# A graph layer's distances taken out of the message product, its neighbour product moved, its set-up interleaved

**Profile.** How to read it: one execution, slowest core, us unless ns; L and a number is a source line. 1 busy time by engine, 2 the same in 40 slices (tenths; PEclk the granted TensorE clock), 3 DMA queues, 4 the chain that set the end, 5 groups by cost and what they waited for, 6 DMA issues and landing times.

```text
span 979.2 us, 20028 instructions
## 1 busy us (share of the span) xinstructions
PE 900.2 (92%) x6067; PEld 787.6 (80%) x6067; DVE 689.2 (70%) x2243; ACT 464.4 (47%) x906; POOL 633.1 (65%) x706
## 2 busy tenths in 40 slices
PE   3799999999999999999999999999999999859980
PEld 3788888888888888888888888888888888647760
DVE  6266777777777877777777777877777777857430
ACT  3344444444444455555555555555555555324440
POOL 5545555555555555777777667777677775757774
PEclk9899999999999999999999999999999999955995
DMA  4114111111110011111111111111111111344310
GB/s 128 33 33 78 33 33 34 33 32 32 32 33 22 15 44 43 53 52 53 52 54 55 54 54 54 54 52 40 39 45 52 51 42 52 111 134 101 90 50 11
DMA packets 80443, 50.64 MB, mean 52 GB/s; under 512 B 15553, under 2 KB 76215, under 8 KB 80259
## 3 DMA queue, kind: packets, MB, share of 16 engines
q1 hardware_dynamic: 61426, 31.06, 11.9%
q0 software_dynamic: 9344, 16.69, 5.0%
q10 hardware_dynamic: 9618, 2.22, 1.3%
HBM read 30.92 MB, written 21.10 MB: 53 GB/s over the span
## 4 chain that ended last, share of the span: by engine, by line
PE 37%; POOL 22%; issue 18%; DVE 11%; ACT 7%; DMA 2%; ACTq 1%; SPq 1%; POOLq 0%; DVEq 0%
PE psum L1381 10%; PE psum L1383 8%; PE psum L1382 8%; POOL out L621 4%; PE psum L1391 4%; POOL sorted_rows L602 4%; DVE work L1291 4%; POOL h_lo L661 3%; POOL work L666 3%; PE psum L1410 2%; PE psum L1421 2%; POOL xn L537 2%; POOL rstd L534 2%; PE psum L1479 2%; POOL att L673 2%
## 5 line engine op out<-in xcount | busy, mean ns | idle before, releaser
L1381 PE MATMUL psum<-h_hi,wt_hi 128*128 128x256 f32 x832 | 249.0, 299 | 0.0
L1383 PE MATMUL psum<-h_hi,wt_lo 128*128 128x256 f32 x832 | 238.6, 287 | 0.0
L1382 PE MATMUL psum<-h_lo,wt_hi 128*128 128x256 f32 x832 | 238.2, 286 | 0.0
L621 POOL DMA_INDIRECT out<-t_out,ids x156 | 158.5, 1016 | 61.0 <-issue 52.4
L1381 PEld LDWEIGHTS psum<-h_hi,wt_hi 128*128 128x128 f32 x832 | 158.1, 190 | 6.1 <-issue 3.8
L1383 PEld LDWEIGHTS psum<-h_hi,wt_lo 128*128 128x128 f32 x832 | 157.8, 190 | 0.0
L1382 PEld LDWEIGHTS psum<-h_lo,wt_hi 128*128 128x128 f32 x832 | 157.6, 189 | 0.0
L602 POOL DMA_INDIRECT sorted_rows<-row,slot x124 | 124.2, 1002 | 39.1 <-issue 35.5
L656 POOL TENSOR_TENSOR h_lo<-h,h_hi 128x256 fp32r<-128x256 f32 x32 | 23.4, 732 | 150.1 <-ACT h_hi L820 150.1
L741 ACT ACTIVATE t_hid<-psum,t_w 32x128 f32<-32x128 f32 x156 | 43.2, 346 | 75.5 <-PE psum L1410 70.8
L1381 PE MATMUL psum<-xnT_hi,wt_hi 128*128 128x512 f32 (+1 forms) x160 | 68.8, 430 | 5.2 <-POOL xnT_lo L648 2.8
(11 more groups left out here) (237 smaller groups left out, 2292.4 us busy)
## 6 DMA issues: line engine op xcount, KB each, us to landing
rows_in<-sorted_rows SPq DMA_DIRECT2D x156, 66.0 KB, 2.0
x_nat<-in_x SPq DMA_DIRECT2D x32, 256.0 KB, 3.3
adj_nat<-in_adj SPq DMA_DIRECT2D x32, 256.0 KB, 2.9
out<-t_out,ids POOLq DMA_INDIRECT x156
sorted_rows<-row,slot POOLq DMA_INDIRECT x124, 2.3
sorted_rows<-fill_row ACTq DMA_DIRECT2D x17, 66.0 KB, 1.6
work<-in_L_gnn_conv_w SPq DMA_DIRECT2D x1, 1088.0 KB
sorted_rows<-fill_row SPq DMA_DIRECT2D x16, 66.0 KB
```

The costliest lines, as they stand in the source:

```text
L621: pool.indirect_dma_start(out=out_rows[:, :], out_offset=bass.IndirectOffsetOnAxis(ap=ids[:, n.par, t:t + 1].bitcast(u32), axis=0), in_=t_ ...
L1381: pe.matmul(dst, wh, hi, start=start, stop=False)
L1382: pe.matmul(dst, wh, lo, start=False, stop=False)
L1383: return pe.matmul(dst, wl, hi, start=False, stop=stop)
```

**Old kernel.**

- time, median of 3 runs: 979.95 us (978.63 to 980.6)
- the profiled execution's own time, span: 980.99 us, 979.2 us
- busy: PE, DVE, ACT, POOL: 900.2, 689.2, 464.4, 633.1 us
- PE busy from 400 to 800 us, granted clock: 396.94 us, 1.00
- starts of the mask product in that stretch: 16, from 405.8 to 799.3 us, 26.2 us apart
- PE waits longest for: the last weight load (L1373), 12.0 us, once
- first half-tap starts: 34.57 us

**Reference program.**

```
# GNN over 128 graphs of 128 nodes, D = 128; x layer-normalised first
h      = relu(bn1(conv1(xT)));  x_conv = relu(bn2(conv2_17taps(h)) + xT).T
s      = x @ w_se.T + b_se                      # three columns
dist   = sq[:, :, None] + sq[:, None, :] - 2 * s @ s.T     # sq = sum(s * s)
A      = exp(-dist) * adj
msg    = relu(x @ w_msg.T + b_msg)
x_nmp  = A @ msg
gi, gh = concat(x_conv, x_nmp) @ w_ih.T + b_ih,  x @ w_hh.T + b_hh
r, z   = sigmoid(gi_r + gh_r), sigmoid(gi_z + gh_z)
n      = tanh(gi_n + r * gh_n)
x      = x_in + (1 - z) * n + z * x
# then 32 experts, top 1: x + relu(relu(ln(x) @ W1[e] + b1[e]) @ W2[e] + b2[e])
```

**Modification.** The three columns of s join the message matrix, so one product gives message and s. From s (and its squares) a table (the pair table) of 32 columns per graph, split in high and low parts, is built for both sides; two transposes turn the tables, and one product of 512 columns with a block-diagonal right side gives the distances of four graphs. This happens in step q itself, between half-taps; the neighbour product stands after the fifteenth half-tap, and the mask product on GpSimd behind the normalising of quad q+1. The message product stands between the first and second gate. ScalarE's order and the loads and turnings of the set-up are changed as well.

```diff
-BN_VECTORS, BIASES, SMALL_ONES = 8, 6, 5
+BN_VECTORS, BIASES, SMALL_ONES = 8, 6, 2
...
-BANKS = (5, 6, 9, 4, 2, 3, 0, 1, 7, 8)
-
-WEIGHT_BANK = (0, 1, 2, 3, 4, 5, 6, 5, 6, 7)
+WEIGHT_ORDER = (5, 6, 9, 4, 7, 8, 0, 1, 2, 3)
+WEIGHT_BANK = (5, 6, 4, 1, 4, 5, 6, 0, 1, 7)
...
-SE_COL = W_SMALL * 128
-SE_ROWS = 67
-WT_COLS = SE_COL + SE_ROWS
+WT_COLS = W_SMALL * 128
+SE = 3
+MSG_COLS = D + SE
+PAIR_ROWS = 32
+AWAY = 4 * PAIR_ROWS
...
-        dist_l = sb("dist_l", [SE_ROWS, 2, TOK])
-        dist_r = sb("dist_r", [SE_ROWS, 2, TOK])
-        msg = sb("msg", [128, 2, TOK])
+        pairs = sb("pairs", [128, 2 * AWAY + 36], f32r)
+        pair_l = sb("pair_l", [128, NODES], f32r)
+        pair_r = sb("pair_r", [128, TOK], f32r)
+        msg = sb("msg", [128, 2, QG, MSG_COLS + SE])
...
+        def pair_rows(first, end, gap=None):
+
+            n = AWAY if gap is None else 2 * gap
+            ap = pairs[:, first:first + n]
+            if gap is None:
+                return ap.rearrange("p (g r) -> p g r", g=QG)[:, :, 0:end - first]
+            return ap.rearrange("p (s c) -> p s c", s=2)[:, :, 0:AWAY].rearrange(
+                "p s (g r) -> p s g r", g=QG)[:, :, :, 0:end - first]
+
+        def both(ap, width):
+
+            return ap.rearrange("p (s g) c -> p s g c", s=1).to_broadcast([128, 2, QG, width])
...
-            sp.dma_start(c2_raw, a["L0_gnn_conv2_w"].rearrange("o i k -> o (i k)")).then_inc(w_loaded, 16)
-            sp.dma_start(c1_raw, a["L0_gnn_conv1_w"].rearrange("o i k -> o (i k)")).then_inc(w_loaded, 16)
...
-            sp.wait_ge(zeroed, 1)
-            for r in (0, 32, 64):
-                sp.dma_start(se_raw[r:r + 3, :], a["L0_gnn_w_se"]).then_inc(w_loaded, 16)
+            sp.dma_start(c1_raw, a["L0_gnn_conv1_w"].rearrange("o i k -> o (i k)")).then_inc(w_loaded, 16)
+
+            sp.dma_start(se_raw, a["L0_gnn_w_se"]).then_inc(w_loaded, 16)
+            sp.dma_start(c2_raw, a["L0_gnn_conv2_w"].rearrange("o i k -> o (i k)")).then_inc(c2_loaded, 16)
+            load_adj(Quad(0))
+            load_x(Quad(1))
...
                     rstd_and_normalize(front)
+                if q.exists():
+
+                    wait_quad(pool, exp_ok, q)
+                    wait_quad(pool, adjT_ok, q)
+                    wait_quad(pool, nmp_done, old)
+                    pool.tensor_tensor(att[:, q.par, :], work[:, E_, :], adjT[:, q.par, :], ALU.mult
+                                       ).then_inc(att_ok, 1)
                 if is_sorted(old):
 
                     if old.n == 0 and old.it is None:
-                        pool.wait_ge(filled, 16)
-                    scatter_rows(old)
+                        pool.wait_ge(ended, 16)
+                    scatter_rows(old, range(0, 2))
                 if back.exists() and q.exists():
                     end_norm(back)
+                if is_sorted(old):
+                    scatter_rows(old, range(2, QG))
...
-                if front.exists():
-
-                    wait_quad(pool, exp_ok, front)
-                    wait_quad(pool, adjT_ok, front)
-                    wait_quad(pool, nmp_done, front + (-2))
-                    pool.tensor_tensor(att[:, p, :], work[:, E_, :], adjT[:, p, :], ALU.mult
-                                       ).then_inc(att_ok, 1)
...
+                    if q.n == -1:
+                        high_weights(5, 6)
...
-                    wait_quad(act, se_done, front)
-                    wait_quad(act, dist_done, front + (-2))
-                    act.activation(dist_r[0:3, p, :], bank[3][0:3, :], ACT.Identity, bias=bse[0:3, :])
-                    act.activation(dist_r[32:35, p, :], bank[3][32:35, :], ACT.Square, bias=bse[32:35, :])
-                    act.activation(dist_l[64:67, p, :], bank[3][64:67, :], ACT.Square, bias=bse[64:67, :]
-                                   ).then_inc(se_sq, 1)
...
                     wait_quad(act, gate_r, q)
                     act.activation(work[:, TR, :], bank[4], ACT.Tanh, bias=vec[:, V_HR:V_HR + 1],
                                    scale=0.5).then_inc(tr_ok, 1)
+                if front.exists():
+                    wait_quad(act, less_ok, front)
+                    act.activation(h1_hi[:, p, 0:2, :, :], h1_less[:], ACT.Copy).then_inc(less_hi_ok, 1)
+                    a_raw, x_raw = msg[:, p, :, D:MSG_COLS], msg[:, p, :, D:MSG_COLS + SE]
+                    wait_quad(act, msg_sum, front)
+                    act.activation(msg[:, p, :, MSG_COLS:MSG_COLS + SE], a_raw, ACT.Square).then_inc(se_sq, 1)
+                    wait_quad(act, pairs_turned, front + (-1))
+                    act.activation(pair_rows(12, 12 + SE), a_raw, ACT.Copy)
+                    act.activation(pair_rows(AWAY, AWAY + SE), a_raw, ACT.Copy)
+                    act.activation(pair_rows(AWAY + 6, AWAY + 6 + SE), a_raw, ACT.Copy)
+                    wait_quad(act, se_sq, front)
+                    act.activation(pair_rows(0, 2 * SE, AWAY + 18), both(x_raw, 2 * SE), ACT.Copy).then_inc(pairs_hi, 1)
+                if q.exists():
                     wait_quad(act, gate_z, q)
                     wait_quad(act, gru_e, q + (-1))
                     act.activation(work[:, TZ, :], bank[5], ACT.Tanh, bias=vec[:, V_HZ:V_HZ + 1],
                                    scale=0.5).then_inc(tz_ok, 1)
                 if q.n == QUADS - 1 and q.it is None:
                     some_ends(0)
-                if front.exists():
-                    wait_quad(act, less_ok, front)
-                    act.activation(h1_hi[:, p, 0:2, :, :], h1_less[:], ACT.Copy).then_inc(less_hi_ok, 1)
...
+                    wait_quad(act, pairs_turned, front)
+                    wait_quad(act, dist_done, front + (-1))
+                    act.activation(pair_l[:], bank[2][:, 0:NODES], ACT.Copy)
+                    for g in range(QG):
+                        rows = slice(g * PAIR_ROWS, (g + 1) * PAIR_ROWS)
+                        last = act.activation(pair_r[rows, g * NODES:(g + 1) * NODES],
+                                              bank[2][rows, NODES:2 * NODES], ACT.Copy)
+                    last.then_inc(pair_lr_ok, 1)
+                    wait_quad(act, pairs_hi, front)
+                    act.activation(msg[:, p, :, 0:D], msg[:, p, :, 0:D], ACT.Relu).then_inc(msg_ok, 1)
                     wait_quad(act, dist_done, front)
                     wait_quad(act, att_ok, front + (-1))
                     act.activation(work[:, E_, :], bank[2], ACT.Exp, scale=2.0).then_inc(exp_ok, 1)
-                    wait_quad(act, msg_sum, front)
-                    act.activation(msg[:, p, :], msg[:, p, :], ACT.Relu).then_inc(msg_ok, 1)
...
-                    wait_quad(dve, se_sq, front)
-                    dve.tensor_copy(dist_l[0:3, p, :], dist_r[0:3, p, :]).then_inc(se_l, 1)
+                if q.n == -1:
+                    low_weights(7, 8)
+                if front.exists():
+                    if front.n == 0 and front.it is None:
+                        dve.wait_ge(bm_loaded, 16 * 2)
+                    wait_quad(dve, msg_done, front)
+                    wait_quad(dve, nmp_done, front + (-2))
+                    for b in range(2):
+                        last = dve.tensor_tensor(msg[:, p, 2 * b:2 * b + 2, 0:MSG_COLS], msg_ps[b][:, :, 0:MSG_COLS],
+                                                 bmsg[:].rearrange("p (o d) -> p o d", o=1)
+                                                 .to_broadcast([128, 2, MSG_COLS]), ALU.add)
+                    last.then_inc(msg_sum, 1)
...
+                    wait_quad(dve, pairs_hi, front)
+                    x_raw = msg[:, p, :, D:MSG_COLS + SE]
+                    dve.tensor_tensor(pair_rows(6, 6 + 2 * SE, AWAY + 6), both(x_raw, 2 * SE),
+                                      both(f(pair_rows(0, 2 * SE)), 2 * SE), ALU.subtract).then_inc(pairs_ok, 1)
...
+            def turn_weights(*groups):
+
+                for g in groups:
+                    used = [u for u in WEIGHT_ORDER[0:WEIGHT_ORDER.index(g)] if WEIGHT_BANK[u] == WEIGHT_BANK[g]]
+                    if used:
+                        pe.wait_ge(w_lo, weights_ready(used[-1]))
+                    dst = bank[WEIGHT_BANK[g]]
+                    if g == W_SMALL // 4:
+                        pe.wait_ge(router_centered, 1)
+                        pe.transpose(dst[:, 0:SE], se_raw, ident[0:SE, 0:SE])
+                        last = pe.transpose(dst[:, SE:SE + EXPERTS], rout_raw, ident[0:EXPERTS, 0:EXPERTS])
+                    else:
+                        if g == W_CONV1 // 4:
+                            pe.wait_ge(bn_scaled, 1)
+                        elif g >= W_SUM // 4:
+                            pe.wait_ge(bn_scaled, 2)
+                        for k in range(4):
+                            last = pe.transpose(dst[:, k * 128:k * 128 + 128], raw(4 * g + k), ident[:])
+                    last.then_inc(w_turned, 1)
...
-                    conv2(q, range(0, 12))
+                    conv2(q, range(0, 3))
```

(143 more changed lines are left out.)

138 lines of the change are left out of this document (70 added, 68 removed).

**Estimate beforehand.** TensorE set the pace before, at 26.2 us a quad; after the change the loop through GpSimd's mask product would, at 27.1. The sum was 980 + 28 (31 quads) - 9 (set-up), or 999 us, range 936 to 1022.

**Outcome.** Run time went up by 2.4%.

The changed kernel takes 1002.54 us (median of 4 runs, 1000.91 to 1004.08), beside 979.29 us for the kernel before: a ratio of 1.0237, 95% interval 1.0221 to 1.0252. It is 23 us slower. The profiled execution has a span of 999.2 us beside 979.2 us, so the trace shows only 20 of these 23 us; it was the fastest of the changed kernel's four runs (1000.91 us).

The account below looks back on a forecast made before the run.

Parts of the forecast that it names:

- the loop: From tanh over GpSimd, neighbour product and gates back to tanh: about 27.1 us a quad, 0.9 more than the 26.2.
- The size of one quad: Steady quads: 0.9 us more than 26.2 us each, from GpSimd's mask product behind rstd and normalising.
- the count of quads: The 0.9 us more a quad was counted for 31 quads, 28 us slower.
- The step that failed: From the stretch from 400 to 800 us, 26.2 us a quad was taken, and 0.9 us added for 31 quads.
- The set-up: Before the first tap: TensorE's 12 us wait for the last weight load goes, first tap perhaps 9 us earlier.
- the sum: Whole kernel: 980 + 28 for the quads - 9 for the set-up, or 999 us.
- The price of the pair table: On TensorE: perhaps 0.5 us of waiting a quad, besides two transposes and one 512-column pass, about 0.25 us each.
- What leaves TensorE: Each quad: three passes of the 67-row projection, 0.69 us, and eight distance matmuls, about 0.95 us to the first tap.
- The way to the other side: Mask product in time: 31 quads give back 1.2 us each, set-up 9, so 935 us; faster had chance 0.36.

**Why the prediction of slower was right, and where it missed.**

The forecast was 999 us, 19 us slower; the kernel took 1002.5 instead of 979.3 us.

**The main cause: GpSimd's mask product moved behind rstd and normalising.** The prediction said that these 3.5 us now stand between the gate difference and the mask product, that the neighbour product, moved only three half-taps back, would wait for it, and that the loop from tanh over GpSimd, neighbour product and gates would set the pace, at 27.1 us a quad. In the trace the two operations take 3.2 us with their gap, TensorE waits 47.0 us for the mask product in 31 quads, where it had not waited before, and a quad with picks takes 27.3 us. With that order alone undone the changed kernel took 982.95 instead of 1002.54 us, and the wait was gone but for 2.0 us. That undoes 19.6 of the 23 us.

**A second order holds the quads with picks too.** The time that this one edit gave back came from the quads without picks (297.1 instead of 317.9 us in sum). Those with picks, in which nearly all of the slowdown lies, took 6.2 us more (496.2 instead of 490.0). The change had also put two of the four row scatters behind the second norm's rstd, and in these quads that made the low part of the next input late. Only with the scatters in one block besides did they fall to 25.9 us, under the 26.2 of the kernel before. The prediction had no term for the scatters. With the scatters alone put back no kernel was run.

**It was the loop, not TensorE's sum of waits.** TensorE waits for the new pair table too, 33.4 us in sum. With the table's transposes and the distance product moved three half-taps later that wait vanished, the one for the mask product rose to 82.1 us, and quads with picks at full clock still took 27.3 us (the kernel took 1047.42 us, as the granted clock fell in other quads). As long as the mask product is what holds, whatever TensorE saves ahead of it is spent waiting there. The forecast shows the same trade: it had TensorE idle 0.5 us a quad for the table and 2.0 for the mask product; measured were 1.07 and 1.4, the same sum.

**The size of one quad was right, the count of quads was wrong.** Forecast were 0.9 us more in each of 31 quads. In the 18 intervals with expert picks it was 1.1 (27.3 instead of 26.2), together 17.7 us from mask product to mask product; in the 13 without it was nothing (24.5 and 24.5). The step that failed took the 26.2 us of the stretch from 400 to 800 for all quads. Without picks the kernel before was not bound by TensorE alone: TensorE waited for the expert choice, 7.0 us in 11 quads. The change divides the row scatters so that the second norm comes earlier, which takes that wait away, and the mask product's wait took its place; that both gave 24.5 us is chance. With the mask product first these quads need 23.0 us, and with the scatters in one block again 24.9.

**The set-up gave back about what was forecast, and the last quad and the end cost what was not.** The first half-tap was to come 9 us earlier than at 34.57; it came at 27.09, 7.5 us earlier. Part of that was lost at once: in the first quad too the mask product stands behind the normalising, TensorE waited 4.5 us for it, and the first neighbour product starts only 2.2 us earlier (37.80 instead of 39.98). From first half-tap to first half-tap the 31 quads cost 23.4 us more, where 28 were forecast. From the last quad's first half-tap to the end it was 4.0 us more, for which the sum had no term; 1.4 of these lie ahead of the last half-tap, and the rest was not taken apart. The three errors, 1.5, 4.6 and 4.0 us, nearly cancel, so it is in part luck that the sum came out within 4 us of the time.

**The price of the pair table was mis-sized.** About 0.5 us of waiting was forecast, 1.07 us was measured. The term left out is VectorE's first gate operation ahead of the table's low part: it took 1.94 us instead of 0.69, as it came to run beside GpSimd's low part of the differences. Held apart, it took 0.68 us and the wait was gone; quads at full clock became only 0.5 us shorter, since GpSimd's order decides, and the kernel took 1005.73 us at a lower granted clock. What leaves TensorE was read a little high as well: from the start of the four distance products to the first half-tap it is 0.81 us (506.87 to 507.68), not 0.95.

**The way to the other side was half there.** It was said that with the mask product in time 31 quads would give back 1.2 us each, for 935 us (980 less 37.2 less 9 is 934). With the order undone the quads without picks gave back 1.5 us, but those with picks nothing: GpSimd then waited 2.55 us for the second norm's variance and came late with the low part of the next input, for which TensorE waited 26.1 us. With the scatters in one block besides, they fell to 25.9 us, 0.3 under the kernel before, and the kernel to 976.3 us, 0.3% under it. No run kept both gains.

**What to carry to other kernels.**

When work is moved on an engine that is 65% busy, count what now stands between its input and its output, and compare that with the slack of the consumer; here the slack was at most 0.2 us and the move cost 3.2. Work out the pace for each kind of iteration, since one order can help one kind and hurt the other. Idle time taken off one wait of a loop returns in the next wait unless the loop itself gets shorter.

**What the runs showed of the hardware.**

- Two waits of 1.1 and 1.4 us a quad left the granted clock at 1.00 from 100 to 800 us. Joined into one of 2.5 us they brought it to 0.86 from 196 to 220 us, and the kernel to 1047 us, although quads at full clock took 27.3 us in both. So with the same sum of idle time its spread changed the clock. It did not do so in every quad: in 14 of the 18 with picks the clock stayed at 1.00 with the same wait.
- A VectorE operation of 128x512 with both inputs in SBUF took 1.94 us while GpSimd subtracted on 128x576 in SBUF (1.43 us long), and 0.68 us apart from it. Another, on 4 columns (the deviation, L1273 in the kernel before), had a mean of 1.31 us beside the same GpSimd operation from 400 to 800 us, and 0.16 us in the kernel after, apart from it. The Trainium skill, page "GPSIMD Engine Reference", section "1. Specifications", says that GpSimd's SBUF interfaces are shared with VectorE and contended by its instructions with two SBUF inputs; these numbers agree. It is not so beside every GpSimd operation: with GpSimd's rstd on 128x4 running all the while (514.89 to 515.93), a VectorE operation of the same form (L1341 in the kernel after) took 0.69 us.

```profile
514.97 0.69 DVE L1341 SCALAR_TENSOR_TENSOR work<-work 128x512 f32<-128x512 f32 x1 [1.57 <-POOL work L693]
```
